# New order of operand splits, of loads for the next head, and of both ends in an eight-head attention kernel with residual and layer norm

## The edit

- Start: the key weights come in three column cuts (a quarter, a quarter, a half) instead of two halves, each piece with its own semaphore; TensorE takes the first set's two quarters one after the other; the query weights are loaded without a wait; the last 74 rows of x are loaded as 64 and 10 rows.
- Next head's loads in SP's order: queries at t = 8 (was 7), output weights at t = 7 still, but ahead of the queries, values at t = 9 (was 6). In SP's program the queries' load stood ahead of the shuffle of the group that ends at t = 7; now it stands behind it.
- Splits: at t = 2 ScalarE makes `product_high` and `high` ahead of the exponential, and VectorE their low parts ahead of the denominator; at t = 4, 6, 8 `product_high` comes ahead of the short copy `double`; at t = 10 VectorE turns the blocks behind `product_low`, `denominator` and `low`; `wout_low` moves from t = 6 to t = 5. The first three-tile stretch of attend covers 4, 3 and 4 key tiles (was 4, 4 and 3).
- End: the product of the last three groups is split in two halves (`half_high`, `half_low`), and its second stretch of attend runs column block by column block (`attend_halves`), as the last group's did; the transposes back of lots 1 and 3 are made earlier, in other PSUM banks.

The diff, with blank lines and context cut:

```diff
@@ -72,7 +72,7 @@
...
     if t < 3:
-        return GROUPS * h - 2, (0, 4, 8)[t], (4, 8, TILES)[t]
+        return GROUPS * h - 2, (0, 4, 7)[t], (4, 7, TILES)[t]
     return GROUPS * h + (t - 1) // 2 - 2, (HALVES[1][0], 0)[t % 2], (TILES, HALVES[0][1])[t % 2]
@@ -202,7 +202,7 @@
         LOTS = ((0, 1), (2, 3), (8, 9), (10,), (4, 5), (6, 7))
-        LOT_BANK = (3, 3, 3, 0, 3, 0)
+        LOT_BANK = (3, 0, 3, 0, 1, 3)
@@ -212,12 +212,18 @@
+        HALVED = GROUPS * H - 3
+        def halves_split(g, d):
+            return HALVED + 2 * (g - HALVED) + d + 1
...
         xt_hi, xt_ready = sem("xt_hi"), sem("xt_ready")
-        w_loaded = [sem(f"w_loaded{b}") for b in range(LANDS)]
+        w_loaded = [sem(f"w_loaded{n}") for n in range(5 * DC)]
         w_hi, w_ready = sem("w_hi"), sem("w_ready")
@@ -258,13 +264,16 @@
         def pieces():
-            half = C * D // 2
-            cut = [(0, k, g * half, (g + 1) * half) for g in range(2) for k in range(DC)]
-            cut += [(m, k, 0, C * D) for m in (1, 2) for k in range(DC)]
-            for n, piece in enumerate(cut):
-                yield *piece, n % LANDS, n // LANDS
-        K_PIECES = 2 * DC
+            for c0, c1 in K_CUTS:
+                for k in range(DC):
+                    yield 0, k, c0, c1, k
+            for m in (1, 2):
+                for k in range(DC):
+                    yield m, k, 0, C * D, (DC * m + k) % LANDS
+        K_CUTS = ((0, C * D // 4), (C * D // 4, C * D // 2), (C * D // 2, C * D))
+        K_PIECES = len(K_CUTS) * DC
         PIECES = K_PIECES + 2 * DC
@@ -322,11 +331,13 @@
                          x[EARLY_X * P:(TILES - 1) * P, :].rearrange("(t p) d -> p t d", p=P)).then_inc(x_loaded, 16)
-            sp.dma_start(xraw[0:LAST, TILES - 1, :], x[(TILES - 1) * P:N, :]).then_inc(x_loaded, 16)
-            for n, (m, k, c0, c1, b, use) in enumerate(pieces()):
-                if n >= LANDS:
-                    sp.wait_ge(w_ready, n - LANDS + 1)
-                sp.dma_start(land[b][:, c0:c1], (wk, wq, wv)[m][k * P:(k + 1) * P, c0:c1]).then_inc(w_loaded[b], 16)
+            for n0, n1 in ((0, 2 * SQ), (2 * SQ, LAST)):
+                sp.dma_start(xraw[n0:n1, TILES - 1, :], x[(TILES - 1) * P + n0:(TILES - 1) * P + n1, :]
+                             ).then_inc(x_loaded, 16)
+            for n, (m, k, c0, c1, b) in enumerate(pieces()):
+                if m == 2:
+                    sp.wait_ge(w_ready, K_PIECES - DC + k + 1)
+                sp.dma_start(land[b][:, c0:c1], (wk, wq, wv)[m][k * P:(k + 1) * P, c0:c1]).then_inc(w_loaded[n], 16)
@@ -424,7 +435,7 @@
                         load_wout(0)
-                if t == 7 and h < H - 1:
+                if t == 8 and h < H - 1:
                     sp.wait_ge(q_ready, TILES * (h + 1))
@@ -434,14 +445,14 @@
                         sp.dma_start(kraw[:, :, :], kscr[:, :, (h + 1) * N:(h + 2) * N]).then_inc(k_loaded, 16)
-                    if t == 6:
+                    if t == 7:
+                        sp.wait_ge(wo_ready, h + 1)
+                        load_wout(h + 1)
+                    if t == 9:
                         sp.wait_ge(v_lo, 2 * (h + 1))
...
                         load_values(h + 1)
-                    if t == 7:
-                        sp.wait_ge(wo_ready, h + 1)
-                        load_wout(h + 1)
                 elif t == 6:
@@ -539,13 +550,15 @@
                     pool.wait_ge(pt_clear, 2)
+                if i == V_SOON:
+                    shuffle_last(1)
                 if i + 2 < H * TILES:
...
                                    ).then_inc(v_moved, 16)
-                if t % 2 == 0 and t < TILES - 1 and GROUPS * h + t // 2 > 0:
+                if t % 2 == 0 and t < TILES - 1 and i not in (0, V_SOON):
                     shuffle_last(GROUPS * h + t // 2 - 1)
...
@@ -625,6 +638,9 @@
+            def double(i):
+                b = i % 2
                 act.wait_ge(normed, i + 1)
@@ -658,6 +674,16 @@
+            def half_high(g, d):
+                c = COLS[g % GROUPS]
+                if d == 0:
+                    act.wait_ge(half_done, g - HALVED + 1)
+                else:
+                    act.wait_ge(av_done, 2 * g + 2)
+                act.wait_ge(y_done, g)
+                nc.scalar.activation(o2[0][:, d, 0:c], o_ps[:, d, 0:c], ACT.Copy).then_inc(o_hi, 1)
@@ -690,7 +716,7 @@
                     values_pack(h)
-                if (t == 1 or t % 2 == 0 and t >= 4) and i > 5 and begun(i) >= 0:
+                if (t == 1 or t % 2 == 0 and t >= 4) and i > V_SOON + 2 and begun(i) >= 0:
                     pack(begun(i))
@@ -706,20 +732,29 @@
                     high(0, 0)
+                if t == 2 and h > 0:
+                    product_high(begun(i))
+                    high(begun(i + 1), 0)
                 exp(i)
...
                     evacuate(n)
-                if t in (2, TILES - 1) and begun(i) >= 0:
+                if i == V_SOON + 1:
+                    pack(begun(i + 1))
+                if i == END:
+                    for d in range(DC):
+                        half_high(begun(i), d)
+                elif t == TILES - 1:
                     product_high(begun(i))
-                if t % 2 == 0 and t >= 2 and i not in (V_SOON, END) and begun(i + 1) >= 0:
+                if t % 2 == 0 and t > 2 and i not in (V_SOON, END):
                     high(begun(i + 1), 0)
                 normalise(i)
+                if t in (4, 6, 8) and begun(i) >= 0:
+                    product_high(begun(i))
+                double(i)
                 if t == (2 if h == 0 else 5):
                     wout_high(h)
-                if t in (4, 6, 8) and begun(i) >= 0:
-                    product_high(begun(i))
                 for n in behind[3:]:
@@ -739,21 +774,17 @@
             end_high(0)
-            product_high(g - 1)
+            half_high(g - 1, 0)
+            half_high(g - 1, 1)
             high(g, 1)
...
-            def last_high(d):
-                act.wait_ge(half_done, d + 1)
-                act.wait_ge(y_done, g)
-                nc.scalar.activation(o2[0][:, d, 0:COLS[-1]], o_ps[:, d, 0:COLS[-1]], ACT.Copy).then_inc(o_hi, 1)
-            last_high(0)
+            half_high(g, 0)
             deviation(4, LAST_TILES[0])
-            last_high(1)
+            half_high(g, 1)
             for t in LAST_TILES:
...
@@ -810,6 +841,8 @@
                     dve.wait_ge(prob_clear, 2)
+                elif t == 0:
+                    dve.wait_ge(blocked, i - 1)
                 nc.vector.tensor_tensor_reduce(
@@ -858,6 +891,11 @@
                 nc.vector.tensor_tensor(o2[1][:, :, 0:c], o_ps[:, :, 0:c], o2[0][:, :, 0:c].bitcast(FP32),
+                                        ALU.subtract).then_inc(o_lo, 1)
+            def half_low(g, d, n0, n1):
+                dve.wait_ge(o_hi, halves_split(g, d))
+                nc.vector.tensor_tensor(o2[1][:, d, n0:n1], o_ps[:, d, n0:n1], o2[0][:, d, n0:n1].bitcast(FP32),
                                         ALU.subtract).then_inc(o_lo, 1)
@@ -881,7 +919,7 @@
                         split_k(h + 1, c)
-                if V_SOON <= i < END and i != V_SOON + 1:
+                if V_SOON <= i < END and i != V_SOON + 1 and t != TILES - 1:
                     turn_blocks(i - 1)
@@ -890,12 +928,20 @@
                     turn_blocks(i - 1)
+                if t == 2 and h > 0:
+                    product_low(begun(i))
+                    low(begun(i + 1), 0)
                 if i == END:
...
                     denominator(i)
-                if t == TILES - 1 and begun(i) >= 0:
+                    for d in range(DC):
+                        half_low(begun(i), d, 0, COLS[begun(i) % GROUPS])
+                elif t == TILES - 1:
                     product_low(begun(i))
-                if i < END:
+                    denominator(i)
+                    low(begun(i + 1), 0)
+                    turn_blocks(i - 1)
+                else:
                     denominator(i)
@@ -906,16 +952,14 @@
                         add(begun(i) - 1)
-                if t == 2 and begun(i) >= 0:
-                    product_low(begun(i))
-                if t % 2 == 0 and t >= 2 and i not in (V_SOON, END) and begun(i + 1) >= 0:
+                if t == 5 and h > 0:
+                    wout_low(h)
+                if t in (6, 8) or t == 4 and h > 0:
                     low(begun(i + 1), 0)
...
                     values_low(h, t - 3)
-                if t == 6 and h > 0:
-                    wout_low(h)
                 if i == END - 1:
...
@@ -970,28 +1009,29 @@
...
             residual(0)
+            residual(1)
             low(g - 1, 1)
...
             statistics(LOTS[0], 1)
-            residual(1)
             statistics(LOTS[1], 2)
...
             inverse(0, 0, 4)
-            product_low(g - 1)
+            half_low(g - 1, 0, 0, COLS[g % GROUPS - 1])
+            half_low(g - 1, 1, 0, COLS[g % GROUPS - 1])
             residual(2)
+            residual(3)
```

(75 more changed lines are left out.)

## The computation

```python
def attention(x, adj, Wq, Wk, Wv, Wout):
    n, d = x.shape
    h = Wq.shape[1] // d                      # 8
    q = (x @ Wq).reshape(h, n, d)             # also k, v
    a = jnp.einsum('hnd,hmd->hnm', q, k) * d ** (-0.5)
    a = a + adj + adj
    a = jnp.where(adj == 0.0, -1000000.0, a)
    a = jax.nn.softmax(a, axis=-1)
    a = jnp.where(adj == 0.0, 0.0, a)
    out = jnp.einsum('hnm,hmd->hnd', a, v)
    return out.transpose(1, 0, 2).reshape(n, h * d) @ Wout
y = layernorm(x + attention(x, adj, Wq, Wk, Wv, Wout))   # eps 1e-5
```

## Where the time went without the edit

| | before |
|---|---|
| time, median of 3 runs | 935.19 us (932.45 to 935.38) |
| the profiled execution, its time / its span | 936.86 / 935.0 us |
| PE busy | 907.9 us (97%) |
| PEld busy | 829.1 us (89%) |
| DVE busy | 626.0 us (67%) |
| ACT busy | 584.4 us (63%) |
| POOL busy | 361.4 us (39%) |
| granted TensorE clock, mean | 0.999 |
| q1, the queue that SP starts | 67.3% of 16 engines' span |
| PE's share of the chain that ended last | 87% |

### One profiled run, no edit

The page is one execution under the profiler, slowest core; times in us unless marked ns, Lnnn a source line. Parts: engine busy times, 40 slices in busy tenths (PEclk is TensorE's granted clock), DMA queues, the critical chain, the costliest instruction groups (busy, mean ns, idle before and its releaser), DMA issues.

```text
span 935.0 us, 14872 instructions
## 1 busy us (share of the span) xinstructions
PE 907.9 (97%) x5525; PEld 829.1 (89%) x5525; DVE 626.0 (67%) x847; ACT 584.4 (63%) x797; POOL 361.4 (39%) x531
## 2 busy tenths in 40 slices
PE   6999999998999999999999999999999999999996
PEld 5999988887989999999999989999999999989896
DVE  5624231127787777776888678777877777877776
ACT  4333344458666866775687668666757776776662
POOL 0001002035544444463445445445444634454524
PEclk9999999999999999999999999999999999999999
DMA  8699997777889697979888979897989898796861
GB/s 290 239 373 363 356 358 271 259 225 203 249 193 259 160 263 184 258 159 255 196 244 171 251 211 224 185 285 175 223 209 249 187 246 215 193 213 166 210 109 60
DMA packets 176960, 213.69 MB, mean 229 GB/s; under 512 B 124424, under 2 KB 145542, under 8 KB 174840
## 3 DMA queue, kind: packets, MB, share of 16 engines
q1 hardware_dynamic: 161784, 184.02, 67.3%
q0 software_dynamic: 15104, 28.72, 16.6%
HBM read 110.70 MB, written 42.29 MB: 164 GB/s over the span
## 4 chain that ended last, share of the span: by engine, by line
PE 87%; DVE 5%; issue 3%; ACT 2%; DMA 1%; POOL 1%; SPq 0%; ACTq 0%; POOLq 0%; DVEq 0%
PE ps L1097 32%; PE ps L1065 30%; PE ps L1031 13%; PE ps L1045 6%; PE ps L1125 5%; DVE pt_lo L843 2%; ACT pt_hi L658 1%; DMA land<-in_wk 1%; DVE k_lo L801 1%; DMA v_hi<-v_lo 1%; PE ps L1111 1%; POOL pt_lo L532 1%; ACT o_hi L666 0%; POOL q_lo L507 0%; POOL q_hi L504 0%
## 5 line engine op out<-in xcount | busy, mean ns | idle before, releaser
L1097 PE MATMUL ps<-pt_hi,v_hi 128*128 128x256 f32 (+1 forms) x868 | 248.9, 288 | 5.2 <-DVE pt_lo L843 4.1
L532 POOL DMA_DIRECT2D pt_lo<-turned x320 | 198.2, 627 | 112.8 <-PE ps L1097 79.0
L1097 PE MATMUL ps<-pt_hi,v_lo 128*128 128x256 f32 (+1 forms) x790 | 227.4, 288 | 0.0
L1097 PE MATMUL ps<-pt_lo,v_hi 128*128 128x256 f32 (+1 forms) x790 | 227.1, 287 | 0.0
L618 ACT ACTIVATE prob<-prob,nmin 128x1354 f32<-128x1354 f32 x88 | 125.7, 1428 | 141.3 <-DVE nmin L813 141.3
L1065 PE MATMUL ps<-k_hi,q_hi 128*128 128x512 f32 x528 | 194.8, 369 | 0.5
L1065 PE MATMUL ps<-k_lo,q_hi 128*128 128x512 f32 x528 | 195.1, 369 | 0.0
L1065 PE MATMUL ps<-k_hi,q_lo 128*128 128x512 f32 x528 | 193.8, 367 | 0.0
L504 POOL TENSOR_TENSOR q_hi<-qraw,zeros 128x256 fp32r<-128x256 f32 x88 | 73.0, 830 | 284.5 <-PE ps L1065 245.3
L1097 PEld LDWEIGHTS ps<-pt_hi,v_hi 128*128 128x128 f32 x868 | 163.8, 189 | 7.2 <-issue 7.2
L843 DVE TENSOR_TENSOR pt_lo<-pt_lo,pt_hi 128x1280 fp32r<-128x1280 f32 (+1 forms) x80 | 137.2, 1715 | 23.8 <-ACT pt_hi L658 23.8
(11 more groups left out here) (114 smaller groups left out, 1319.0 us busy)
## 6 DMA issues: line engine op xcount, KB each, us to landing
edge<-e_spill SPq DMA_DIRECT2D x85, 677.0 KB, 6.5
pt_lo<-turned SPq DMA_DIRECT2D x192, 88.0 KB, 4.8
pt_lo<-turned POOLq DMA_DIRECT2D x192, 88.0 KB, 4.4
kraw<-k_spill SPq DMA_DIRECT2D x8, 1354.0 KB, 7.7
qraw<-q_spill SPq DMA_DIRECT2D x8, 1354.0 KB, 12.2
v_spill<-v_out SPq DMA_DIRECT2D x40, 256.0 KB, 3.4
vraw<-v_spill SPq DMA_DIRECT2D x8, 1280.0 KB
e_spill<-edge SPq DMA_DIRECT2D x11, 677.0 KB, 9.2
```

What stands on the lines that cost most here:

```text
L532: pool.dma_start(dst[SQ * q:SQ * q + SQ, 0:nb, a * WIDE[j]:a * WIDE[j] + w], src[SQ * a:SQ * a + SQ, q:BLOCKS:4, 0:w]).then_inc(moved_last ...
L1097: last = nc.tensor.matmul(o_ps[:, d, 0:c], v[:, d * P:(d + 1) * P], p[:, 0:c], start=k == 0 and n == 0, stop=k == TILES - 1 and n == 1)
```

## Expected

TensorE was taken to bound the kernel almost everywhere, busy for 907.9 of 935.0 us. Savings at start, middle and end gave 935.2 - 1 - 2.5 - 1 = 930.7 us, range 927.0 to 935.0.

## On the chip

Run time went up by 2.0%.

| | before | after |
|---|---|---|
| time, median | 935.29 us (4 runs, 932.45 to 937.88) | 954.01 us (4 runs, 950.12 to 960.07) |
| ratio | | 1.0201, 95% interval 1.0169 to 1.0234 |
| profiled execution, time / span | 936.86 / 935.0 us | 960.07 / 958.3 us |

The account below looks back on a forecast made before the run.

Parts of the forecast that it names:

- side case: Head changes: queries issued some 5 us later come too late for their split, giving 938 us; chance of slower 0.10.
- three terms of the sum: Savings of TensorE idle time at the start (1 us), in the middle (2.5 us) and at the end (1 us).
- bad case: Late queries stall each of seven head changes by 1 us or more, giving 938 us; chance of slower 0.10.
- The start: Before the first projection: quartered weights remove a 0.61 us wait, x may land a little sooner; 1 us.
- half a sentence: At the start: the last rows of x sent as 64 + 10 instead of 74 may land a little sooner.
- The middle: Waits on the probabilities' and product's splits, roughly 9 us in all, shrink by 2.5 us through reordered splits.
- The end: Last product's split in halves by column block lets the second product run over the first split; 1 us.
- bare split of the product: At the end: 0.61 and 0.70 us of product splitting stand bare in the chain, once more at 912.3 us.

Follow-up runs that it names:

- both loads as before: The changed kernel with the next head's queries loaded at t = 7 ahead of the transfers and its values at t = 6: 931.57 us, ratio 0.9943.

## Looking back

### Why the prediction was wrong

I forecast 930.7 us, faster; the kernel took 954.0 us against 935.3 us. A cost that I had named only as a side case, and that the sum put at nothing, was there at every head change. The gains without this cost came near the forecast (4.5 us forecast, 6.6 us measured), in part by luck, since each of the three terms of the sum was off.

**The main cause: the next head's queries are loaded too late.** They have to land and be split by GpSimd before TensorE can begin that head's scores. With only this load put back to t = 7, ahead of the eight transfers that shuffle the fourth group's probabilities in SyncE's queue, the changed kernel took 929.4 us, 24.6 us less. With only this load moved to t = 8 in the kernel before, that kernel took 969.8 us against 936.1 us. TensorE's wait on the queries' low split is 24.8 us in the changed kernel and 0.6 us with the load put back.

**The step that failed: the sum put the queries' later load at nothing, because I took it to be "issued some 5 us later" and gave a stall one chance in ten.** It is issued 11.3 us later: 16.9 us after the start of tile 8's scores in place of 5.6 us. The queue is in order, and what stands ahead of the load adds up: SyncE waits for VectorE's block transpose until 8.0 us after tile 8's scores began, starts eight transfers in 7.6 us (0.6 us each at first, 1.4 to 1.6 us at the end), then the output weights' load (0.7 us) and an edge load (0.5 us). I had added up neither the wait nor the issue of eight DMAs. The trace of the kernel before showed both: the queries' load was issued at 428.95 us, the transfers began at 431.41 us and took SyncE 12.46 us to start. That alone would have put the load 15 us later; it became 11.3 us because the eight were started faster. Before, with the queries' and the values' load both ahead of them, they took 11.5 to 15.4 us per head; with the queries' load alone ahead 7.9 to 8.2 us. The Trainium skill, "DMA: Bandwidth & Descriptors", section "Anatomy of one DMA — SWDGE (gpsimd) path", says that waits on semaphores happen in the issuing sequencer, ahead of the dispatch. The traces agree for SyncE: the first of the eight transfers starts 8.0 us after tile 8's scores began whether the queries' load stands ahead of it or behind it; with it ahead, 2.5 us lie between the two issues (428.95 and 431.41 us). The same page, "Issuing engines are not separate DMA queues", calls the sequencer's time to start a DMA usually small beside the DMA. Here one such transfer took SyncE 0.95 us on average, beside 4.5 us (median) from issue to landing, and eight in a row took 7.6 us, more than one of them takes to land; the measurement decides.

**The second half of that step: the margin.** Before, the load took some 12 us, and GpSimd could start to split 16.6 to 20.1 us after tile 8's scores began in heads 1 to 6; the scores of the next head were due at 24.2 us and the two halves of the split take 1.5 us. The margin was 2.6 to 6.1 us, and in the first head there was none: its split ended at 24.2 us. The load did get quicker (8.8 us median in place of 12.2 us), and that gave back 3.4 of the 11.3 us. By these figures a delay of 5 us would, as an estimate, have cost 1.6 us net and fitted into the margin of heads 1 to 6, so the size of the delay is what decided there. Where the quicker load comes from: with the queries early, moving only the values' load from ahead of it to behind it took it from 12.4 to 6.7 us. The transfers were no obstacle, as it is quickest with them right behind it. The 7.9 us that are left, less the margin, are an estimate of 1.8 to 5.3 us; the stalls measured 2.4 to 4.9 us. Of the three longest, 1.1 to 1.2 us are a slower split by GpSimd (2.7 to 2.8 us in place of 1.5 us), one half of which began during VectorE's split of the probabilities; that this is the reason was not tested.

**The price of a stall.** I had priced the bad case at 938 us, with 1 us or more for each of seven heads. The last tile of each head ran 2.5 to 5.1 us long, and after such a stall the granted clock was 0.63 in the head looked at: its scores took 5.97 us in place of 3.72 us. Together the tiles at the seven head changes took 32.8 us more than before in the profiled execution, some 25 us in the stall and some 8 us in the slower tile behind it. TensorE's busy time rose by 6.7 us (907.9 to 914.6) for the same 5525 products, so not all of the loss is idle time. With the load right behind the eight transfers, 1.3 us earlier, the load also landed 1.6 us quicker (medians), the stalls were 1.2 us or less, the clock stayed at 1.00, and the kernel took 939.75 us: the second part of the price had gone. The Trainium skill, "TensorE: Matmul & The Clock Gate", section "What's actually happening", describes this: an array that has idled is given the lower of its two clocks. The trace agrees for the stall of 4.9 us (0.63 after it) and for five of the others; after the second, 2.4 us long, the granted clock stayed at 1.00.

**The start: forecast 1 us, measured 3.1 us** (scores of tile 0 at 142.6 in place of 145.7 us). The wait for the first weights' split shrank from 0.61 to 0.24 us and did not go. Larger was what I had put in half a sentence: x was there earlier, the wait ahead of the second transposes fell from 2.36 to 0.96 us, and the first projection began at 11.02 in place of 12.97 us. TensorE also reached its fast pace (0.37 us per product) at 13.36 in place of 17.94 us, after six slow products in place of thirteen, another 1 us. Which part of the change brought x sooner, and whether that set the earlier fast pace, was not tested.

**The middle: forecast 2.5 us, measured 4.7 us with the queries put back** (tile 0 to tile 87 in 740.8 in place of 745.5 us). In an undisturbed head the tiles took 90.0 us before and 88.7 us with the queries put back: tile 3 0.5 us and tile 7 0.7 us shorter, tile 1 0.7 us shorter and tile 2 0.6 us longer, where a stretch of `attend` was cut anew. The waits on the splits went from 9.1 to 4.4 us. One of the rows that I had counted with them (2.7 us ahead of the output projection) names no split; it stays, at 2.6 us, where only the queries were moved, and is in no kernel that has the rest of the change. Not every head gained: the first took 2.9 us longer than before, and tiles 3 to 5 of heads 1, 4 and 7 took 1.3 to 2.4 us more than in the other heads, for a reason that is not shown. Of the single reorderings none was tested alone.

**The end: forecast a gain of 1 us, measured a loss of 1.9 us with the queries put back.** The bare split of the product at 899.17 to 900.51 us went (the projection behind it began 8.9 in place of 9.4 us after the scores of tile 87), but TensorE only came sooner to its next wait, for the last group's probabilities. From the scores of tile 87 to the end it was 43.8 us before, 46.5 us in the changed kernel and 45.7 us with the queries put back. The last lines of the changed kernel's chain:

```profile
909.39 6.63 DMA pt_lo<-turned
...
916.12 0.38 POOL pt_lo L566
...
916.57 0.58 SPq L418
...
924.38 4.62 DMA pt_lo<-turned
...
929.01 1.59 ACT pt_hi L674
...
930.63 1.89 DVE pt_lo L876
...
934.65 2.76 PE ps L1176 x12
937.40 5.03 PE ps L1140 x30
```

The last group's blocks landed no earlier than before, relative to tile 87's scores (ScalarE took them up at 17.2 us against 15.9 us), the wait grew from 0.7 to 2.6 us, and the 42 products behind it took 7.8 us against 6.3 us, at a granted clock of 0.78 against 1.00. The chain names what held the blocks: the last group's transfers wait for a memset of GpSimd, and that for the landing of the group before, whose last transfer landed 4.2 us after the start of tile 87's scores, against 2.3 us before (6.6 us from issue to landing in place of 4.7 us). With both loads as before this stretch took 43.6 us, with a wait of 1.3 us and no slow products. Why these transfers land later, and the last blocks with them by 0.6 to 1.3 us in three of the traces, is not shown.

**Right:** that TensorE bounds the kernel; that about half of its waits on the splits could go; and the way in which it could become slower. Wrong was to leave this way out of the sum without adding up the queue ahead of the load.

### What to carry to other kernels

When a load moves behind others in an in-order queue, add up everything that will stand ahead of it: the semaphore waits of its new neighbours and the issue time of every DMA among them, and hold the sum against the margin of the consumer. On a kernel that is 97% TensorE, a stall has two prices, its own length and, after most of the longer ones, the slower clock behind it; shortening stalls of 2.4 to 4.9 us to 1.2 us gave back two thirds of the first (the wait fell from 24.8 to 8.1 us) and all of the second. A wait is put down to the operation that ended it: ask whether that operation itself ran longer than elsewhere, as GpSimd's split did here, before you call the load late. Removing a wait pays only up to the next datum that has not landed, as the end showed.

### What the runs showed of the hardware

- Stalls of 1.2 us left the granted clock at 1.00, six times in one trace. Stalls of 2.4 to 4.9 us were followed by scores of 5.3 to 6.0 us in place of 3.9 us (on TensorE's timeline) in six of seven heads of the changed kernel. After one stall of 2.4 us the clock stayed at 1.00 (scores 4.0 us), after another of 2.4 us it was 0.73 over the next 6 us (scores 5.5 us), so the length of the stall does not settle it. With the queries put back, two waits of 1.9 us were each followed by a clock of 0.72 over the next 6 us.
- Starting a DMA of 88 KB from SyncE took 0.6 us for the first of a row of eight and 1.1 to 1.6 us for the last in the changed kernel; the eight took 7.2 to 7.8 us. With the queries' load of 1.35 MB alone ahead of them they took 7.9 to 8.2 us, and with the values' load of 1.28 MB ahead as well 11.5 to 17.0 us.
- With the queries' load early, it landed in 6.7 us (median) with the values' load behind it and in 12.4 us with it ahead.
- A half of GpSimd's split (128 x 256) took 0.7 us as a rule. When it began while VectorE was making a low part of the keys, values, output weights or probabilities, it ended, with one exception, 0.5 to 0.75 us after VectorE did, and took up to 2.3 us (102 of 113 such halves in six traces over 0.85 us; one of the other 943). The cause was not tested.
